# A post-norm attention and LoRA-expert layer: biases and residual written into the accumulator banks ahead of the products

**Profiler page.** The page is one execution under the profiler, slowest core; times in us unless marked ns, Lnnn a source line. Parts: engine busy times, 40 slices in busy tenths (PEclk is TensorE's granted clock), DMA queues, the critical chain, the costliest instruction groups (busy, mean ns, idle before and its releaser), DMA issues.

```text
span 219.3 us, 4794 instructions
## 1 busy us (share of the span) xinstructions
PE 193.1 (88%) x1985; PEld 163.0 (74%) x1985; DVE 158.2 (72%) x216; ACT 74.1 (34%) x135; POOL 51.7 (24%) x67
## 2 busy tenths in 40 slices
PE   2999766899995899999995799999995899999990
PEld 2877645787784798887784797887883798879790
DVE  0729793689997985554997984636998989885153
ACT  3448863293202623163202622281212441022100
POOL 7031633105232300114233200114325000211011
PEclk9999996999999699999999999999999999999999
DMA  6999274310503320011403310102302111011011
GB/s 214 338 342 294 58 213 121 63 36 3 96 6 48 99 48 3 0 48 48 96 0 48 109 34 0 48 21 67 62 14 37 39 31 31 3 49 49 3 48 48
DMA packets 12897, 15.98 MB, mean 73 GB/s; under 512 B 5576, under 2 KB 6864, under 8 KB 12880
## 3 DMA queue, kind: packets, MB, share of 16 engines
q1 hardware_dynamic: 11392, 13.12, 23.1%
q10 hardware_dynamic: 1488, 2.62, 3.8%
HBM read 9.44 MB, written 2.10 MB: 53 GB/s over the span
## 4 chain that ended last, share of the span: by engine, by line
PE 38%; DVE 27%; issue 16%; ACT 6%; DMA 6%; POOL 4%; SPq 2%; DVEq 0%; POOLq 0%; ACTq 0%
PE ps_lin L707 7%; DVE k_T L494 6%; PE ps_lin L709 6%; PE ps_lin L708 6%; DMA v_diag<-in_L_attn_wv_dram 6%; PE ps_turn L707 4%; DVE resid L554 4%; PE ps_turn L709 3%; PE ps_turn L708 3%; DVE probs_T L548 2%; DVE q_T L494 2%; DVE stats L530 2%; POOL qk_tok L272 2%; DVE resid L537 2%; PE ps_att L787 2%
## 5 line engine op out<-in xcount | busy, mean ns | idle before, releaser
L707 PE MATMUL ps_lin<-w_hi,feat_hi 128*128 128x512 f32 (+1 forms) x96 | 38.4, 400 | 0.0
L708 PE MATMUL ps_lin<-w_lo,feat_hi 128*128 128x512 f32 (+1 forms) x96 | 37.5, 391 | 0.0
L709 PE MATMUL ps_lin<-w_hi,feat_lo 128*128 128x512 f32 (+1 forms) x96 | 37.4, 390 | 0.0
L272 POOL TENSOR_TENSOR qk_tok<-qk_tok,bias 128x512 f32<-128x512 f32 x16 | 21.5, 1348 | 38.4 <-ACT qk_tok L362 38.4
L263 POOL TENSOR_TENSOR var_eps<-moments,eps 128x1 f32<-128x1 f32 x16 | 3.2, 203 | 112.2 <-DVE moments L532 107.8
L775 PE MATMUL ps_att<-k_diag,q_T 128*32 128x128 f32 x512 | 17.8, 298 | 4.9 <-DMA k_diag<-k_T 4.9
L707 PEld LDWEIGHTS ps_lin<-w_hi,feat_hi 128*128 128x128 f32 x96 | 18.0, 188 | 4.5 <-issue 0.8
L494 DVE STREAM_TRANSPOSE q_T<-qk_tok 128x1024 f32<-128x1024 f32 x8 | 16.5, 2062 | 6.5 <-POOL qk_tok L272 5.9
L709 PEld LDWEIGHTS ps_lin<-w_hi,feat_lo 128*128 128x128 f32 x96 | 18.0, 188 | 4.2
L708 PEld LDWEIGHTS ps_lin<-w_lo,feat_hi 128*128 128x128 f32 x96 | 18.1, 188 | 3.6
L775 PEld LDWEIGHTS ps_att<-k_diag,q_T 128*32 128x32 f32 x512 | 15.9, 122 | 6.3 <-issue 5.3
(11 more groups left out here) (101 smaller groups left out, 401.9 us busy)
## 6 DMA issues: line engine op xcount, KB each, us to landing
k_diag<-k_T SPq DMA_DIRECT2D x32, 64.0 KB, 2.4
out_dram<-tok SPq DMA_DIRECT2D x7, 256.0 KB, 2.1
v_diag<-v_T SPq DMA_DIRECT2D x26, 64.0 KB, 2.0
x_in<-_attn_hidden_states_dram SPq DMA_DIRECT2D x3, 512.0 KB, 3.5
probs<-in_L_attn_wq_dram SPq DMA_DIRECT2D x2, 512.0 KB, 4.6
probs_T<-in_L_attn_wk_dram SPq DMA_DIRECT2D x1, 1024.0 KB, 7.7
v_diag<-in_L_attn_wv_dram SPq DMA_DIRECT2D x1, 1024.0 KB, 12.4
probs<-in_L_ffn_lora_down_dram SPq DMA_DIRECT2D x4, 256.0 KB, 10.1
```

The lines of the kernel that those rows point to most:

```text
L272: nc.gpsimd.tensor_tensor(qk_tok[:, w, u, 0:D], qk_tok[:, w, u, 0:D], bias[:, w, :], ALU.add)\
L707: nc.tensor.matmul(out, left[0], right[0], start=first, stop=False)
L708: nc.tensor.matmul(out, left[0], right[1], start=False, stop=False)
L709: return nc.tensor.matmul(out, left[1], right[0], start=False, stop=last)
```

**Timings so far.**

- time, 3 runs: 222.75 us median (222.44 to 222.92)
- span of the profiled execution, first to last instruction: 219.3 us (its own time is not on the page)
- busy TensorE / VectorE / ScalarE / GpSimd: 193.1 / 158.2 / 74.1 / 51.7 us
- share of the span: 88% / 72% / 34% / 24%
- mean granted TensorE clock: 0.984
- 16 evictions of q and k on ScalarE (L362), mean: 584 ns
- 16 bias additions to q and k on GpSimd (L272), mean: 1348 ns
- 8 bias additions to v on GpSimd (L278), mean: 1534 ns
- 8 transposes of v on VectorE (L512), mean: 1065 ns
- 7 residual additions to the outputs on VectorE (L600), mean: 691 ns

**Task.**

```python
def attention(x):                       # wl, bl do not reach the output
    q = (x @ wq.T + bq).reshape(B, S, H, D)          # H = 32, D = 16
    k = (x @ wk.T + bk).reshape(B, S, H, D)
    v = (x @ wv.T + bv).reshape(B, S, H, D)
    scores = einsum('bshd,bstd->bsht', q, k) / sqrt(D)
    return einsum('bsht,bstd->bshd', softmax(scores), v).reshape(B, S, E)

def ffn(x):
    base = einsum('bsi,oi->bso', x, W_org)
    scores = einsum('bk,ek->be', einsum('bi,ki->bk', x.mean(axis=1), Wq), lora_keys) / sqrt(K)
    h = einsum('bsi,eir->bser', x, lora_down)
    return base + einsum('be,bser,ero->bso', softmax(scores), h, lora_up)

x = layernorm(x + attention(x))
out = layernorm(x + ffn(x))
```

**Patch.** ScalarE writes the bias into the accumulator bank before the products of k, q and v, which then add onto it without clearing the bank; only q of the first sequence keeps its GpSimd addition. Likewise the residual (x1) is written into the bank ahead of the outputs, and the statistics and the second normalisation read the bank. v is transposed straight out of the bank. The gate's region of the bank is zeroed by VectorE, since no product there clears it. On ScalarE the casts of x for v's products move into the step, between the bias writes and evictions; VectorE and TensorE have the contexts interleaved earlier among q and k, and both transposes of v now precede the low parts of x1. The load of lora_up is issued earlier. All loops over sequences are unrolled in the program. SyncE no longer hands the tile of y back through a semaphore of its own.

```diff
-        half_banks = (ps_lin[:, 1, 0:D // 2], ps_att[:, 0, 0, 0:D // 2])
+        half_banks = (ps_lin[:, 1, 0:D // 2], ps_turn[:, 0, D // 2:D])
...
-                pool.wait_ge(proj_kept, at(b, 3 * U, qk_place(b, u, w)))
-                nc.gpsimd.tensor_tensor(qk_tok[:, w, u, 0:D], qk_tok[:, w, u, 0:D], bias[:, w, :], ALU.add)\
+            def add_bias(u):
+
+                pool.wait_ge(proj_kept, u + 1)
+                nc.gpsimd.tensor_tensor(qk_tok[:, 0, u, 0:D], qk_tok[:, 0, u, 0:D], bias[:, 0, :], ALU.add)\
                     .then_inc(biased, 1)
...
-            pool.wait_ge(bias_loaded[2], 16)
-            for u in range(U):
-                add_bias_v(0, u)
-            with pool.Fori(1, B - 1) as b:
-                step(b)
+            for b in range(1, B - 1):
+                for n in range(2):
+                    for u in range(U):
+                        inverse_deviation(b - 1, u, n)
...
+                if b > 1:
+                    act.wait_ge(out_made, at(b - 1, U, 0))
+                for u in range(U):
+                    act.wait_ge(made, at(b, U, u + 1))
+                    nc.scalar.copy(target[:, u].rearrange("p c (k m) -> p c k m", k=NQ),
+                                   source[:, :, u * P:(u + 1) * P].bitcast(F32)
+                                   .rearrange("p c (m k) -> p c k m", k=NQ)).then_inc(xv_made, 1)
...
                 place = qk_place(b, u, w)
                 act.wait_ge(proj_made, at(b, 3 * U, place))
+                wait_if_any(act, qk_turned, at(b - 1, 2 * U, place))
                 nc.scalar.copy(qk_tok[:, w, u, 0:D], ps_lin[:, (place - 1) % 2, :]).then_inc(proj_kept, 1)
...
-            def keep_qk(b, u):
-
-                act.wait_ge(qk_turned, at(b - 1, 2 * U, 2 * u + 2))
-                for w in range(2):
-                    keep(b, u, w)
-
-            def keep_v(b, u):
-
-                wait_if_any(act, y_free, b)
-                act.wait_ge(proj_made, at(b, 3 * U, 2 * U + u + 1))
-                nc.scalar.copy(v_tok[:, u, :], ps_lin[:, u, :]).then_inc(proj_kept, 1)
+            def seed_qk(b, u, w):
+
+                place = qk_place(b, u, w)
+                if place > 2:
+                    act.wait_ge(proj_kept, at(b, 2 * U, place - 2))
+                nc.scalar.copy(ps_lin[:, (qk_place(b, u, w) - 1) % 2, :], bias[:, w, :]).then_inc(qk_seeded, 1)
+
+            def seed_first_qk(b, bank):
+
+                act.wait_ge(v_turned, at(b - 1, U, bank + 1))
+                if b > 1:
+                    act.wait_ge(y_made, at(b - 2, U, bank + 1))
+                seed_qk(b, 0, bank)
+
+            def seed_v(b, u):
+
+                act.wait_ge(proj_kept, at(b, 2 * U, 2 + u + 1))
+                nc.scalar.copy(ps_lin[:, u, :], bias[:, 2, :]).then_inc(v_seeded, 1)
+
+            def seed_out(b, u, source):
+
+                nc.scalar.copy(ps_lin[:, u, :], source[:, u, :]).then_inc(out_seeded, 1)
...
             def step(b):
-                keep_qk(b, 0)
+                seed_first_qk(b, 0)
+                x_hi_for_v(b)
+                seed_first_qk(b, 1)
+                keep(b, 0, 0)
+                seed_qk(b, 1, 0)
                 place_rest_of_v(b - 1)
-                keep_qk(b, 1)
-                for u in range(U):
-                    keep_v(b, u)
+                x_lo_for_v(b)
+                keep(b, 0, 1)
+                seed_qk(b, 1, 1)
+                keep(b, 1, 0)
+                seed_v(b, 0)
+                keep(b, 1, 1)
+                seed_v(b, 1)
                 keep_x(b)
                 x1_high(b - 1)
+                act.wait_ge(v_turned, at(b, U, 1))
+                seed_out(b - 1, 0, x1)
                 exponentials(b, 0)
                 gate_exp(b - 1)
+                act.wait_ge(gexp_made, b)
+                seed_out(b - 1, 1, x1)
                 h_high(b - 1, fill=lambda: exponentials(b, 1))
...
             keep(0, 0, 0)
+            act.wait_ge(bias_loaded[1], 16)
+            seed_qk(0, 0, 1)
             weights_high(4, 5)
             keep(0, 1, 0)
-            weights_high(6, 7, 8)
-            x_for_v(0)
+            seed_qk(0, 1, 1)
+            weights_high(6, 7)
+            act.dma_start(up_raw, lora_up.rearrange("e r o -> (e r) o").rearrange("(m p) o -> p m o", p=P))\
+                .then_inc(up_loaded, 16)
+            weights_high(8)
...
+            act.wait_ge(gexp_made, B)
+            seed_out(B - 1, 0, pre1)
+            act.wait_ge(y_made, at(B - 2, U, 2))
+            nc.scalar.copy(half_banks[0], pre1[:, 1, HALVES[0]]).then_inc(half_seeded, 1)
             h_high(B - 1)
+            act.wait_ge(h_lo_made, at(B - 1, M, M // 2))
+            nc.scalar.copy(half_banks[1], pre1[:, 1, HALVES[1]]).then_inc(half_seeded, 1)
...
             def turn_heads(b, u, w):
 
-                dve.wait_ge(biased, at(b, 3 * U, qk_place(b, u, w)))
+                if b == 0 and w == 0:
+                    dve.wait_ge(biased, u + 1)
+                else:
+                    dve.wait_ge(proj_kept, at(b, 2 * U, qk_place(b, u, w)))
...
-                dve.wait_ge(biased, at(b, 3 * U, 2 * U + u + 1))
-                nc.vector.transpose(v_T[:, u], v_tok[:, u, :].rearrange("p (t d) -> p d t", d=HD))\
+                dve.wait_ge(proj_made, at(b, 3 * U, 2 * U + u + 1))
+                nc.vector.transpose(v_T[:, u], ps_lin[:, u, :].rearrange("p (t d) -> p d t", d=HD))\
                     .then_inc(v_turned, 1)
...
-            def add_outputs(b, u, x1=x1):
+            def clear_gate(bank, read, value):
+
+                dve.wait_ge(read, value)
+                nc.vector.memset(ps_lin[:, bank, 0:E], 0.0).then_inc(gate_zeroed, 1)
+
+            def output_moments(b, u):
 
                 dve.wait_ge(out_made, at(b, U, u + 1))
-                nc.vector.tensor_tensor(pre2[:, u, :], ps_lin[:, u, :], x1[:, u, :], ALU.add).then_inc(pre2_made, 1)
-                dve.wait_ge(pre2_made, at(b, U, U + u + 1))
-                moments_of(u, 1, pre2)
+                moments_of(u, 1, ps_lin[:, u, :])
+
+            def normalise_x1(b, u, target=x1):
+
+                normalise(b, u, 0, target, pre1[:, u, :], x1_made)
+
+            def normalise_y(b, u):
+
+                if u == 0:
+                    wait_if_any(dve, y_stored, at(b, 16 * U, 0))
+                normalise(b, u, 1, y, ps_lin[:, u, :], y_made)
 
             def step(b, before_last_low=None):
                 turn_q(b, 0)
+                add_attention(b - 1, 0)
                 turn_k(b, 0)
-                add_attention(b - 1, 0)
                 turn_q(b, 1)
-                normalise(b - 1, 0, 0, x1, pre1, x1_made)
+                normalise_x1(b - 1, 0)
+                add_attention(b - 1, 1)
                 turn_k(b, 1)
-                add_attention(b - 1, 1)
-                normalise(b - 1, 1, 0, x1, pre1, x1_made)
+                normalise_x1(b - 1, 1)
+                turn_v(b, 0)
                 shift_scores(b, 0)
-                turn_v(b, 0)
+                turn_v(b, 1)
+                clear_gate(1, v_turned, at(b, U, U))
                 x1_low(b - 1)
-                turn_v(b, 1)
                 turn_probs(b, 0)
...
-            with dve.Fori(1, B - 1) as b:
+            for b in range(1, B - 1):
                 step(b)
-                add_outputs(b - 1, 0)
+                output_moments(b - 1, 0)
                 x_low(b + 1, 0)
-                normalise(b - 1, 0, 1, y, pre2, y_made)
+                normalise_y(b - 1, 0)
                 x_low(b + 1, 1)
-                add_outputs(b - 1, 1)
-                normalise(b - 1, 1, 1, y, pre2, y_made)
+                output_moments(b - 1, 1)
+                normalise_y(b - 1, 1)
...
+                seeded = b > 0 or w > 0
+                if seeded:
+                    pe.wait_ge(qk_seeded, at(b, 2 * U, place - U))
                 for c in range(C):
                     if before_chunk:
                         before_chunk(c)
                     cols = slice(u * P, (u + 1) * P)
                     ins = product(ps_lin[:, bank, :], (feat_hi[:, c, cols], feat_lo[:, c, cols]),
-                                  (w_hi[:, w, c, :], w_lo[:, w, c, :]), c == 0, c == C - 1)
+                                  (w_hi[:, w, c, :], w_lo[:, w, c, :]), c == 0 and not seeded, c == C - 1, seeded)
...
-                pe.wait_ge(proj_kept, at(b, 3 * U, 2 * U + u - 1))
+                pe.wait_ge(v_seeded, at(b, U, u + 1))
...
+                pe.wait_ge(gate_zeroed, b + 1)
                 for r in range(NQ):
                     for c in range(C):
                         ins = nc.tensor.matmul(ps_lin[Q * r:Q * r + Q, bank, 0:E],
                                                x1_sum[:, c:c + 1].to_broadcast([P, Q]),
-                                               gate[:, c, :], start=(c == 0), stop=(c == C - 1))
+                                               gate[:, c, :], start=False, stop=(c == C - 1), skip_group_check=True)
...
```

(159 more changed lines are left out.)

36 lines of the change are left out of this document (6 added, 30 removed).

**Predicted.** TensorE was taken as the bound, idle mainly in waits for x1 (8.5 us) and the k_diag copies (4.9 us). Gains of 8 us in the steps, 2 from the load and 0.5 from the last additions gave 212.2 us, range 206.5 to 218.0.

**After the run.** Change in run time: -3.8%.

| | before | after |
|---|---|---|
| time, median (range) of 4 runs each | 222.67 us (222.44 to 222.92) | 214.84 us (214.13 to 215.34) |
| ratio, 95% interval | | 0.9624 [0.9583, 0.9666] |

A forecast was written before the change was run, and what follows sets the result against it.

The forecast's parts named there:

- the 10.5 us of the forecast: Whole kernel: forecast gain, 8 us from the steps, 2 from the earlier lora_up load, about 0.5 from the last additions.
- the last additions: The last additions of the kernel: about 0.5 us of gain was expected from them.
- What bounds a step: Middle steps: TensorE runs nearly without a gap except waits for x1's transposes, 8.5 us in all, most of which goes.
- The four pieces on VectorE's chain: First q to x1: earlier start, no GpSimd addition (1.30 us), faster residual addition and normalisation; x1 3 to 4 us sooner.
- What v's second transpose gives back: Each step: v's second transposition stands ahead of the x1 remainders that the next products need, costing about 1.1 us.
- 2.6 us per step: Three middle steps: net gain from x1 coming sooner, less v's second transposition; 8 us in all.
- The earlier load: First batch: loading lora_up earlier frees the k_diag copies of 2 us of their 4.9 us wait.
- The way in which it could be slower: Bank writes: TensorE waits out each of 31 at 0.58 us, 18 us, ending near 230 us; chance of slower 0.10.

**Why the forecast of 212.2 us came out 2.6 us low.**

**The main cause.** The kernel went from 222.67 to 214.84 us for two reasons that have little to do with each other. First, GpSimd's bias additions left the path from the projections to x1. With only these additions taken out of the kernel before, and the biases left out of the result, it took 215.84 us (ratio 0.9679 [0.9588, 0.9771]), and a full step, from the first hidden product of one sequence to that of the next, took 44.9 us instead of 48.1. The changed kernel writes the biases into the banks instead, and its full steps take 45.3 us: 5.6 us less over the two. Second, one load was issued earlier. With only the load of lora_up moved ahead the kernel before took 218.44 us (ratio 0.9811 [0.9707, 0.9915]), and its start, from the first projection to the first hidden product, fell by 4.9 us. Together these would be 10.5 us. In the start, which holds most of step 1, the whole change gains only 2.0 us of the 4.9: the rest of the change costs 2.9 us there, above all by a new wait of 5.5 us for a bank write in step 1.

Set against the 10.5 us of the forecast, the two full steps gave 5.6 us where 5.2 were counted, step 1 and the load together 2.0 where 4.6 were counted, and the last additions nothing where 0.5 was counted.

**What bounds a step: right.** The forecast said that TensorE runs without a gap but for its wait for the x1 transposes, and that this wait goes. It was 8.5 us in three waits, and is not in the list after. In a full step TensorE was busy for 44.6 of 48.0 us before and is for 44.7 of 45.3 us after, at a granted clock of 1.00 both times; without the bias additions it was 44.5 of 44.9 us. So TensorE's own work bounds a step once the wait is gone.

**The four pieces on VectorE's chain: right in kind, small in size.** The forecast named casts of x that no longer stand ahead of the first eviction, GpSimd's addition between eviction and transpose, and two VectorE operations that GpSimd slowed. It had x1 3 to 4 us sooner in a step, although these pieces add up to 4.6 us by its own numbers; x1 is 5.4 us sooner (20.0 us after the last outputs instead of 25.4). The first eviction begins only 0.8 us sooner, where 1.4 were counted, since ScalarE first writes the other bank, which the normalisation of y still reads. GpSimd's addition gives 1.3 us, the two operations 1.9 us. One piece the forecast left out: VectorE's last normalisation of x1 waited 0.93 us for the reciprocal deviation from GpSimd, and the new order puts the transpose of k into that gap. Some 0.5 us of the 5.4 stay unassigned.

The operations that ran beside GpSimd's additions are shorter: residual additions 1088 ns in the mean instead of 1321, normalisations of x1 479 instead of 876. With the additions removed from the old kernel they were 1085 and 515 ns, so the additions were the cause. The Trainium skill, "SBUF — State Buffer", section "Who interferes with whom", has a VectorE instruction with two SBUF inputs contend with a GpSimd instruction that reads SBUF. The trace of before agrees: a residual addition, whose two inputs lie in SBUF, began 0.44 us after a GpSimd addition of 1.55 us and took 2.03 us instead of 1.10. The normalisation, with one such input, was held up too: it began 0.07 us after a GpSimd addition of 1.26 us and took 1.48 us instead of 0.47. These are the two additions:

```profile
106.76 1.55 POOL L272 TENSOR_TENSOR qk_tok<-qk_tok,bias 128x512 f32<-128x512 f32 x1 [3.69 <-ACT qk_tok L362]
...
119.34 1.26 POOL L278 TENSOR_TENSOR tok<-tok,bias 128x512 f32<-128x512 f32 x1
```

That x1 came earlier than forecast did not become time, since TensorE is the bound once the wait is gone.

**What v's second transpose gives back: wrong.** The forecast took off 1.1 us because this transpose would stand ahead of the low parts of x1, for which TensorE's next products wait. Those products waited 0.9 us in each full step before and do not wait after. So the 2.6 us per step come out near partly by luck: of TensorE's idle time in a full step 2.5 us of the wait for x1 and these 0.9 us went, and 0.6 us for the copies of k came.

**2.6 us per step: right in two of three.** The two full steps shorten by 2.7 and 2.9 us. The third was to be step 1, and it failed: there the gain of the bias path, a wait for x1 of 3.4 us, was lost to a wait that the change brought in. The first projection of step 1 now needs its bank written by ScalarE, which has the write behind the exponentials of sequence 0 in its order. TensorE waits 5.5 us for it, and afterwards works at a lower granted clock. The windows of the kernel after (us; busy us of TensorE, its weight loads, VectorE, ScalarE, GpSimd; granted clock, DMA share, GB/s):

```profile
40.00:42.00 2.00, 1.81 (x53) 1.58 (x55) 1.53 (x3) 1.95 (x3) 0.00 (x0) 1.00 0.39 98
42.00:48.00 6.00, 0.64 (x24) 0.37 (x16) 5.96 (x7) 1.61 (x4) 0.00 (x0) 0.81 0.05 11
48.00:53.00 5.00, 4.86 (x12) 3.66 (x12) 1.40 (x2) 2.57 (x3) 0.00 (x0) 0.55 0.00 0
53.00:58.00 5.00, 5.00 (x77) 4.16 (x77) 4.00 (x5) 2.44 (x4) 0.00 (x0) 1.00 0.23 56
```

TensorE does 0.64 us of work in the six from 42 to 48, and the clock is 0.55 of full speed, near the lower of its levels (1.2 of 2.4 GHz), in the five after. The 12 matmuls of that projection follow each other at 0.43 us there and at 0.23 us elsewhere, some 2 us more. The kernel before has such stretches in its start too, behind its waits for the copies of k and for x1 (a granted clock of 0.50 from 35 to 38 us and 0.57 from 72 to 76), and TensorE's busy time in the start is the same, 58.7 us before and 58.6 after. So against the kernel before the clock costs nothing more; the new wait does.

This write was the last of several waits. With the first two writes of step 1 moved, the first ahead of ScalarE's last exponentials of sequence 0 and the second right behind them, the start shortened by only 1.0 us (66.96 to 65.92) and the kernel took 213.12 us: TensorE then waited 3.5 us for the copies of k, whose transpose the new order puts behind the attention. So the step of the forecast that failed is not that it forgot one write; it took the gain of a steady step for the first one, where the work ahead of it is another.

**The earlier load: right in kind, sized too small.** The forecast gave it 2 us of the 4.9 us wait. Alone, in the kernel before, it shortens the start by 4.9 us in the trace, and the kernel by 4.2 us by the ratio; with the load put back late the changed kernel took 219.98 us, 4.3 us more by the ratios. In the kernel before the load is issued among the four first copies of k, the slowest of which takes 6.3 us to land; with the load early each takes 2.3 to 2.4 us. Nearly the whole wait counted: TensorE's wait for the copies of k falls from 4.9 to 1.0 us, and ScalarE's wait of 2.8 us for the load itself goes as well.

**The last additions: wrong.** The 0.5 us counted for them do not show: from the third hidden product to the end of the span it is 45.7 us before and after. One addition of 0.42 us ahead of the last statistics is gone, but the last two normalisations now read the bank and take 0.54 and 0.53 us instead of 0.41 each, and the rest is within a few tenths on TensorE.

**The way in which it could be slower: the condition was real, the count was not.** The forecast's rival had TensorE wait out each of 31 bank writes, 18 us. It waited for one; the others, of 0.6 us each or less, were done before TensorE came to them. The price of a write depends on where it stands in ScalarE's order: with TensorE's and VectorE's old order under ScalarE's new one the kernel took 237.3 us, and with the old order on all three 216.9 us. In that old order the bank writes and the zeroing of the gate's region cost 1.6 us of the 3.2 us per step that GpSimd's leaving gives (46.5 against 44.9 us); the new order gives 1.2 of them back (45.3 us). Alone, in the kernel before, the new order made it slower, 226.51 us (ratio 1.0172 [1.008, 1.0264]): it takes TensorE's wait for x1 away and brings its waits for the copies of k from 4.9 to 13.3 us.

Neither the unrolled loops nor the residual written into the bank was timed alone; the unrolling is part of the run with the new order. Nor was GpSimd's addition between eviction and transpose timed apart from the slower VectorE beside it; their shares above, 1.3 and 1.9 us, are read from the timelines.

**What to carry to other kernels.**

A bias that goes into the accumulator ahead of the products removes a whole engine from the path between eviction and use, and that engine's disturbance of VectorE; but each write is a new condition for the next product, so its place in the writing engine's queue has to be found together with the order on the other engines, not after it. Count the first and the last pass of a pipelined loop by themselves: the steady step's gain does not carry over where the work ahead is another. And when small copies wait in the start, look at which large load was issued just before them or among them: moving one load was worth over half of the measured gain.

**What the runs showed of the hardware.**

- A transpose of v by VectorE, 128x512 in float32, takes 711 ns out of the accumulator bank and 1065 ns out of SBUF (1059 ns with GpSimd's additions taken out, so they are not the reason).
- A normalisation goes the other way: reading the bank it takes 809 ns, reading SBUF 545 ns for the same tile. The Trainium skill, "VectorE: DVE Perf Modes", section "Why PSUM operands drop a tier", has float32 operands in PSUM run without a faster mode; the trace agrees in direction, with these two numbers.
- A ScalarE copy of 128x512 from SBUF into the bank takes 590 ns, as long as one out of it (583 ns).
